# Where the router's leftover work sits: a third choice and affinities moved behind the last tile, first masks made chunk by chunk

**Profiler page.** One profiled execution on the slowest core, in us unless ns is written; L12 is line 12 of the kernel. 1 busy time (PEld: TensorE's weight loads), 2 busy tenths in 40 slices (PEclk: granted clock), 3 DMA queues, 4 the chain that ended last, 5 costly groups with the idle time before them and its releaser, 6 DMA issues. The chain is left out here.

```text
span 1143.2 us, 26300 instructions
## 1 busy us (share of the span) xinstructions
PE 1070.3 (94%) x8570; PEld 883.3 (77%) x8570; DVE 976.4 (85%) x1897; ACT 709.3 (62%) x1766; POOL 544.8 (48%) x952
## 2 busy tenths in 40 slices
PE   5899999999878989999999999998888999999998
PEld 4688888888655678788788878887866888888886
DVE  7699999999877887998989898764726999999997
ACT  5556666666555575756667666677746566666664
POOL 4232222222126776876667778879722322222221
PEclk9899999999977889999999999999959999999999
DMA  2467767776502101001110111110003777777773
GB/s 59 94 144 149 157 149 156 149 156 150 108 23 70 41 21 61 23 25 41 42 42 21 42 42 42 55 57 5 5 8 85 153 158 147 158 147 158 147 158 90
DMA packets 83016, 101.06 MB, mean 88 GB/s; under 512 B 57136, under 2 KB 70640, under 8 KB 74992
## 3 DMA queue, kind: packets, MB, share of 16 engines
q1 hardware_dynamic: 81872, 99.38, 39.0%
q10 hardware_dynamic: 1056, 0.52, 0.2%
HBM read 97.36 MB, written 2.51 MB: 87 GB/s over the span
## 5 line engine op out<-in xcount | busy, mean ns | idle before, releaser
L387 ACT ACTIVATE silu_f<-bank 128x512 f32<-128x512 f32 (+1 forms) x264 | 158.1, 599 | 164.1 <-PE bank L595 94.0
L264 POOL CAST whi<-raw 128x256 fp32r<-128x256 f32 (+1 forms) x128 | 65.2, 509 | 371.9 <-issue 215.7
L593 PE MATMUL bank<-xhi,whi 128*128 128x512 f32 x520 | 205.8, 396 | 6.2 <-DVE act_f L506 4.7
L521 DVE TENSOR_TENSOR act_f<-gated_f,mask_f 128x512 f32<-128x512 f32 x256 | 194.4, 759 | 19.8 <-DVE gated_f L509 5.9
L595 PE MATMUL bank<-xhi,wlo 128*128 128x512 f32 x520 | 204.6, 393 | 0.0
L594 PE MATMUL bank<-xlo,whi 128*128 128x512 f32 x520 | 204.5, 393 | 0.0
L397 ACT ACTIVATE ahi_f<-act_f 128x512 fp32r<-128x512 f32 (+1 forms) x264 | 166.9, 632 | 56.2 <-DVE act_f L521 41.1
L527 DVE TENSOR_TENSOR alo_f<-act_f,ahi_f 128x512 fp32r<-128x512 f32 (+1 forms) x264 | 184.3, 698 | 2.0 <-ACT ahi_f L397 1.6
L509 DVE TENSOR_TENSOR gated_f<-silu_f,bank 128x512 f32<-128x512 f32 x256 | 173.5, 678 | 8.7 <-PE bank L595 8.7
L1650 PE MATMUL bank<-ctab,hot 128*128 128x128 f16 x2048 | 129.1, 222 | 9.2 <-DVE G L1531 7.7
L1132 POOL TENSOR_TENSOR tmp<-G,trig 128x128 f32<-128x128 f32 x240 | 133.1, 584 | 4.1 <-DVE G L1531 3.8
(11 more groups left out here) (211 smaller groups left out, 1984.1 us busy)
## 6 DMA issues: line engine op xcount, KB each, us to landing
mask_f<-mask_dram_f SPq DMA_DIRECT2D x124, 512.0 KB, 6.2
idxb<-idx_dram SPq DMA_DIRECT2D x30, 512.0 KB, 3.7
raw<-n_ffn_expert_gate_k_dram SPq DMA_DIRECT2D x64, 64.0 KB, 5.8
raw<-in_ffn_expert_up_k_dram SPq DMA_DIRECT2D x64, 64.0 KB, 5.5
raw<-n_ffn_expert_down_k_dram SPq DMA_DIRECT2D x64, 64.0 KB, 5.2
cwin<-cpad SPq DMA_DIRECT2D x80, 16.0 KB, 2.1
mask_dram_f<-weightT_f SPq DMA_DIRECT2D x4, 256.0 KB, 3.0
out_dram<-xs SPq DMA_DIRECT2D x4, 256.0 KB, 2.7
```

What stands on the lines that cost most here:

```text
L387: act_e.activation(silu[m % 2][rows, :], gate_ps[m % 2][rows, :], ACT.Silu).then_inc(silu_done, 1)
L521: dve.tensor_tensor(act[m % 2][:, :], gated[m % 2][:, :], mask[slot][:, c * CHUNK:(c + 1) * CHUNK], ALU.mult).then_inc(masked_done, 1)
L593: pe.matmul(out, whi[slot][rows, i, :], hi[rows, :], start=first, stop=False)
```

**Old kernel.**

| | us |
|---|---|
| median of three runs | 1144.37 (1142.85 to 1144.41) |
| the profiled execution's own time | 1144.97 |
| its span | 1143.2 |
| TensorE busy, matmuls | 1070.3 (94%) |
| VectorE busy | 976.4 (85%) |
| ScalarE busy | 709.3 (62%) |
| GpSimd busy | 544.8 (48%) |
| granted TensorE clock, mean | 0.963 |
| first FFN: VectorE's four `add_up` | 26.33 to 30.65 |
| first FFN: one `add_up` (reduce, add, reciprocal) | 26.33 to 27.16 |
| second to last tile: choice of the third chunk | 819.04 to 821.07 |
| the addition of `affinities` | 1.71 |
| one `keep` on GpSimd | 0.72 |
| `add_up` for three chunks | 841.03 to 842.55 |

**Task.**

```python
def ffn(h):                                  # h = layernorm(x)
    affinity = sigmoid(h @ router_w)         # 64 experts
    top_scores, top_idx = top_k(affinity, 8)
    top_w = top_scores / (sum(top_scores) + 1e-09)
    router_mask = sum_k one_hot(top_idx) * top_w
    shared = (silu(h @ shared_gate) * (h @ shared_up)) @ shared_down
    act = silu(h @ gate[e]) * (h @ up[e])    # width 64, every expert, every token
    routed = sum_e (act * router_mask[e]) @ down[e]
    return shared + routed
x = x + 0.5 * ffn(layernorm(x))
x = x + attention(layernorm(x))              # 96 keys a query: 64 local, 32 chosen by an indexer
x = x + 0.5 * ffn(layernorm(x))
```

**Change tried.** In the attention, `affinities` moves from the second to last tile (position 4) to the last tile (position 3, behind `invert`, ahead of `add_up`), the choice of the third chunk from the second to last tile (position 4) to the last tile (position 1), and the three `keep` to position 4 of the last tile. In the first FFN, VectorE's `add_up` of chunks 1 to 3 stands between the first products, and TensorE turns weights and makes first masks one chunk at a time between the gate products; ScalarE's copies follow that order. The second FFN's own program is as before.

```diff
--- before.py
+++ after.py
@@ -400,16 +400,20 @@
                 step(0, 0)
                 step(1, 1)
                 high(0, 0)
+                weights_out(0)
+                high(1, 1)
+                weights_out(1)
                 step(2, 2)
-                high(1, 1)
+                mask_out(0)
+                weights_out(2)
+                high(2, 2)
+                mask_out(1)
                 step(3, 3)
-                high(2, 2)
-                for c in range(NC):
-                    weights_out(c)
+                weights_out(3)
+                mask_out(2)
                 step(4, 4)
                 high(3, 3)
-                for c in range(NC):
-                    mask_out(c)
+                mask_out(3)
                 for k in range(5, 12):
                     step(k, k % 8)
                     high(k - 1, (k - 1) % 8)
@@ -493,8 +497,7 @@
             if ahead is None:
                 for c in range(NC):
                     choose(c)
-                for c in range(NC):
-                    add_up(c)
+                add_up(0)
 
             def product(k, m):
 
@@ -529,6 +532,8 @@
 
             product(0, 0)
             for k in range(1, 4):
+                if ahead is None:
+                    add_up(k)
                 product(k, k)
                 low(k - 1, k - 1)
                 if ahead is not None and k == 2:
@@ -633,17 +638,23 @@
                     logits(c - 1)
                 logits(NC - 1)
                 pe.wait_ge(split_done, 2)
-                for c in range(NC):
-                    pe.wait_ge(xT_split, c + 1)
-                    up_step(0, c, c, c)
-                for c in range(NC):
-                    weights_turned(c)
+                pe.wait_ge(xT_split, NC)
+                up_step(0, 0, 0, 0)
+                up_step(0, 1, 1, 1)
+                weights_turned(0)
+                weights_turned(1)
+                up_step(0, 2, 2, 2)
+                first_mask(0)
+                weights_turned(2)
+                up_step(0, 3, 3, 3)
+                first_mask(1)
+                weights_turned(3)
+                first_mask(2)
                 pe.wait_ge(split_done, 6)
                 up_step(1, 0, 4, 4)
-                for c in range(NC):
-                    first_mask(c)
+                first_mask(3)
+                up_step(1, 1, 5, 5)
                 pe.wait_ge(mask_made, NC)
-                up_step(1, 1, 5, 5)
                 down_step(0, 0, 0, 0, first=True, split=4)
                 down_step(0, 1, 1, 1, first=True)
                 up_step(1, 2, 6, 6)
@@ -982,6 +993,9 @@
         return last
 
 
+AHEAD_CHOICES = ((NT - 2, 2), (NT - 2, 3), (NT - 1, 1))
+
+
 def attn_phase(nc, x, x_out, const, banks, setup, ahead):
 
     ctx = ExitStack()
@@ -1199,8 +1213,9 @@
                     if i == NT - 2 and 1 <= p <= Ahead.DONE:
                         pool.wait_ge(a_emptied, A_AT[("fT", p - 1)] + 1)
                         ahead.tokens_low(pool, p - 1)
-                    if i == NT - 1 and p < Ahead.DONE:
-                        ahead.keep(pool, p)
+                    if i == NT - 1 and p == 4:
+                        for c in range(Ahead.DONE):
+                            ahead.keep(pool, c)
 
         @blk.scalar
         def _(act):
@@ -1555,13 +1570,12 @@
                         ln_subtract(dve, x, ahead.xn, ahead.moments, 0, ahead.normed, Ahead.CHUNKS[0], 0)
                     if i == NT - 2 and p < 2:
                         ln_subtract(dve, x, ahead.xn, ahead.moments, p + 1, ahead.normed, Ahead.CHUNKS[p + 1], 0)
-                    if i == NT - 2 and p >= 2:
-                        c = p - 2
+                    if (i, p) in AHEAD_CHOICES:
+                        c = AHEAD_CHOICES.index((i, p))
                         dve.wait_ge(a_emptied, A_AT[("fl", c)] + 1)
                         link(choose_top(dve, link, ahead.lg, ahead.top, ahead.rep, c))
-                    if i == NT - 2 and p == 4:
+                    if i == NT - 1 and p == 3:
                         ahead.affinities(dve, link)
-                    if i == NT - 1 and p == 3:
                         ahead.add_up(dve, link)
             out(NT - 1)
```

**Outcome.** The edit saved 0.8% of the run time.

| | before | changed |
|---|---|---|
| median | 1144.39 us (4 runs, 1142.85 to 1145.61) | 1136.40 us (4 runs, 1134.06 to 1137.18) |
| ratio | | 0.992, 95% interval 0.9904 to 0.9936 |
| profiled execution's own time, its span | 1144.97, 1143.2 | 1136.81, 1135.0 |
| granted TensorE clock, mean | 0.963 | 0.968 |

The kernel is 8.0 us faster by the two medians, within the forecast range. The recorded ratio is not the quotient of these medians (that would be 0.993); its interval stands for 7.3 to 11.0 us. The busy times hardly moved (VectorE 976.4 to 975.8 us, TensorE 1070.3 to 1066.3 us): the time came out of waits and out of the clock.

What follows compares the result with a forecast made beforehand. TensorE paces most of the span but waits for VectorE at both changed places. Attention's end -5.1 -2.5 +2.0 +1.1 = -4.5 us, first FFN -2, second FFN +0.5: 1144.4 - 6.0 = 1138.4 us, range 1134.5 to 1142.5.

Steps and rivals of the forecast that it cites:

- The stall of 5.1 us goes: Attention's last tile: the first bias no longer waits for VectorE's reciprocal of the affinities, 5.1 us saved.
- Full clock saves 2 to 3 us over the tile's three steps, and the third choice takes 2.0 back: Attention's last tile: TensorE keeps full clock longer, 2 to 3 us saved; the third choice there costs about 2.0 us.
- An 11.0 us chain of VectorE and GpSimd closes the tile, 1.1 us longer than the old tail: Last tile, last inverse to last output addition: addition, reciprocal, keeps and sums take 11.0 us against 9.9, costing 1.1 us.
- First FFN: VectorE's first product 3.5 us earlier, 2 us of it kept: First FFN: first product, behind four add_ups at 30.68, can start 3.5 us earlier; 2 us of that counted as gain.
- TensorE's filling-in: First FFN: TensorE's turning and masks fill waits between products; no separate size given within the 2 us gain.
- Second FFN: 0.5 us lost to a low clock at its start: Start of the second FFN: it may start at a low clock, costing 0.5 us.
- The sum, 6.0 us faster: Whole kernel: 6.5 us gained less 0.5 us for the second FFN, 1144.4 to 1138.4 us.
- the clock term: Attention's last tile: full clock for more of three 5 us steps, 2 to 3 us saved, entered as 2.5 us.
- the choice's cost: Attention's last tile: the third choice, now in this tile, takes about 2.0 us back.

**Why the prediction was right, and where it was not.**

**Main cause of the outcome.** The change is 8.0 us faster (1144.4 to 1136.4) mostly because TensorE, relieved of a long idle stretch, keeps its full clock through much of the attention's last tile. In the kernel before, the first of that tile's four biases, which ScalarE's exponentials need, stood 5.1 us behind VectorE's long reciprocal, and TensorE idled behind it. The tile, from its first scores to its output addition, went from 28.8 to 22.1 us, 6.7 us. With 18 idle-filling matmuls put into the kernel before, and nothing else, it fell to 22.3 us, though that 5.1 us stall was still there. With the idle filled in the changed kernel as well it took 20.8 us. So with the clock held in both, moving the reciprocal and the choice is worth 22.3 - 20.8 = 1.5 us; the other 5.2 of the 6.7 us are clock. The choice had no part in the gain: with the third choice alone put back to the second to last tile, this tile took 20.1 us, 2.0 us less than in the changed kernel.

**Why it is only 1.5 us with the clock held.** The stall goes (5.06 to 0.12 us between the first scores and the first bias, 4.9 us), but the time from the first bias to the last inverse grows by 1.2 us (9.3 to 10.55), and the tail behind the last inverse grows by 2.2 us (7.3 to 9.5), since VectorE's reciprocal, GpSimd's three multiplications and the sums now stand there. Of the 1.2 us the choice accounts for 0.7 (with it put back the stretch took 9.8 us). The other 0.5 are left of a wait that the stall had hidden: the second bias, whose scores were ready when the stall ended, now waits 1.39 us for them. The work was moved, not removed.

**The clock.** In the kernel before TensorE idled 4.26 us (825.87 to 830.13):

```profile
825.23 0.64 PE L1631 MATMUL bank<-GT,QT 64*32 64x128 f32 x16
...
830.13 1.20 PE L1713 MATMUL bank<-wvo,CT 128*128 128x128 f32 x4 [4.26 <-ACT CT L1258]
```

It then ran at a granted clock of 0.50, 1.2 GHz, until about 856, even while it was 99% busy from 830 to 840. The Trainium skill, "TensorE: Matmul & The Clock Gate", section "Part 1: The HAM clock gate", says of the gate: "the default state is throttled, and activity releases the throttle." The traces agree in that the filled kernels hold 1.00 where the unfilled ones show 0.50 to 0.55. The 10 us at 99% busy and 0.50 do not fit the sentence, and what released the clock at about 856 no run shows.

Point by point:

- *The stall of 5.1 us goes.* Right: 4.9 us.
- *Full clock saves 2 to 3 us over the tile's three steps, and the third choice takes 2.0 back, net 0.5 us.* The mechanism was right, the terms were mis-sized, and the trace of the kernel before has two steps of 5 us, not three (its four biases stand 1.6, 5.0 and 5.0 us apart). From first bias to last inverse the time went from 13.2 to 10.5 us, net 2.7. Filling the idle alone took that stretch to 9.3 us, so the clock is worth 3.9 there; and with the choice alone put back to its old tile it took 9.8 us, so the choice takes back 0.7. Part of its 1.8 us fell into a time when VectorE would have waited for TensorE anyway. The second bias's wait for its scores, which the prediction did not have, takes back the other 0.5.
- *An 11.0 us chain of VectorE and GpSimd closes the tile, 1.1 us longer than the old tail.* This step failed, and its number came out close (10.8 us) by luck. The prediction set the chain against the old tail of 9.9 us as if that were fixed, but the old tail was long because of the half clock (7.3 us with the idle filled). The chain needed only 9.5 us; its addition took 0.67 us and not the 1.71 of its old place. What ended the tile was TensorE, on which the output addition waited 1.3 us longer. Its clock had fallen at about 829.2 us, at the end of 1.58 us without work: the choice held up the third bias by 1.4 us, ScalarE made the exponentials behind it and a copy of the context before the copy that TensorE's next product needed, and TensorE stood. With the idle filled, the chain did end the tile, at 9.5 us.
- *First FFN: VectorE's first product 3.5 us earlier, 2 us of it kept.* Right in the main: the product came 3.4 us earlier (30.68 to 27.25), and the second routed gate product 2.6 us earlier on average (43.1 us in three traces of the old first FFN, 40.5 us in four of the new one). At the last tile's first scores 1.7 us of it were left on average (821.3 and 819.6 us in the same traces). The first FFN's part alone gave a ratio of 0.9952 (0.9936 to 0.9969). The prediction gave TensorE's filling-in a share; with VectorE's sums spread alone, and TensorE's order as before, that gate product came just as early, at 40.2 us, with a ratio of 0.9971 (0.996 to 0.9982). So that share is not shown in the traces; the two intervals overlap and do not exclude one.
- *Second FFN: 0.5 us lost to a low clock at its start.* Not shown. It started at half clock in both kernels, so there was no such loss to come. The time from the last tile's output addition to the end was 1.8 us longer in the changed kernel's trace, but over the traces whose program there was the same and that started it at half clock it ran from 292.3 to 296.2 us, and this difference says nothing of the change. Two kernels with TensorE's idle filled started it at full clock; it took 289.9 us in one and 293.6 us in the other, so what the start is worth stays open.
- *The sum, 6.0 us faster.* 8.0 was measured, in the range (1134.5 to 1142.5). The attention's end gave 6.7 instead of 4.5 us, because the clock term was too small and the choice's cost too large; the first FFN gave 1.7 to 2.6 us, depending on where it is read, against the 2 taken.

Left open: what sets the scatter of the long stretches (up to 3.9 us with the same code; in the first FFN 1.3 us of it go with half or full clock at about 30 us), and why the two parts alone gave 7.3 and 5.5 us by their ratios, more than the 9.2 us of the whole by its own, beyond that their intervals allow it.

**What to carry to other kernels.**

A stall of another engine costs TensorE twice where it then runs at half clock. Before work is moved to take such a stall away, fill TensorE's idle stretch with matmuls into a bank about to be overwritten: this tells how much of the planned gain is clock. Here 18 of them shortened the tile by 6.5 us without moving anything. When a change moves several things, put each back alone: here the third choice, moved along with the rest, cost 2.0 us in the tile. When serial work is moved behind the last wait of a stage, count the whole chain behind it again at full clock: a 9.5 us chain that hid beside TensorE's 10.8 us at half clock set the end once TensorE was fast (7.3 us without the chain).

**What the runs showed of the hardware that was not expected.**

- The clock fell after an idle stretch of only 1.58 us in the changed kernel, in a tile in which TensorE otherwise had work until then (5.68 of 6 us busy from 822 to 828). With the choice put back there was no idle stretch above 0.3 us there, and the clock fell about 5 us later (834.4 against 829.2), in the second of two idle stretches of 1.2 us.
- An addition over 128x768 fp32 on VectorE took 1.71 us in the kernel before, where GpSimd had begun a 128x512 subtraction 0.1 us ahead of it (821.00, for 1.27 us), and 0.67 us in the changed kernel, where GpSimd had nothing running as it began. The comparison of 128x256 that closes a choice took 0.29 us with GpSimd idle, 0.30 us while GpSimd worked on its 128x416 operation, and 1.30 us where such a subtraction had begun 0.12 us ahead of it. Such a cost, read at one place of a kernel, does not hold at another.
- The granted-clock column reads 1.00 from 20 to 30 us in the changed kernel, while 512-column matmuls of the first gate products start 0.43 us apart (24.51, 24.94 and 25.37), the pace seen elsewhere at 0.50; at 1.00 they start 0.23 us apart elsewhere. With the first FFN's part alone the column reads 1.00 from 30 to 35 us, and such matmuls start 0.43 us apart there too (30.99 and 31.42). In these places the pace of equal matmuls says more than the column.
